# One layer's next table moved out of the edge loop into whole passes, and a quarter of the outer products moved from ScalarE to VectorE

**Trace summary.** One profiled execution on the slowest core, in us unless ns is written; L12 is line 12 of the kernel. 1 busy time (PEld: TensorE's weight loads), 2 busy tenths in 40 slices (PEclk: granted clock), 3 DMA queues, 4 the chain that ended last, 5 costly groups with the idle time before them and its releaser, 6 DMA issues.

```text
span 5308.1 us, 114946 instructions
## 1 busy us (share of the span) xinstructions
PE 4124.1 (78%) x23018; PEld 2480.2 (47%) x23019; DVE 2826.7 (53%) x8099; ACT 2178.7 (41%) x7134; POOL 3391.3 (64%) x3399
## 2 busy tenths in 40 slices
PE   3888888886666666668888877788888878888888
PEld 1444444444444444446666643333434344444444
DVE  5566666654333333346666654555555444545554
ACT  1344444432222222246666653444444334444443
POOL 0777777765777777723333326777777657777776
PEclk9899898988888888889999978998898889999999
DMA  2222222222222222233333312222222222222222
GB/s 78 72 74 80 78 79 80 82 74 72 79 80 79 80 80 79 78 108 99 96 97 98 98 32 61 70 71 71 70 71 72 64 58 71 73 72 72 72 73 68
DMA packets 317443, 406.15 MB, mean 77 GB/s; under 512 B 124984, under 2 KB 228136, under 8 KB 317240
## 3 DMA queue, kind: packets, MB, share of 16 engines
q0 software_dynamic: 156288, 267.35, 17.8%
q1 hardware_dynamic: 155542, 135.00, 8.9%
q10 hardware_dynamic: 5538, 3.00, 0.3%
HBM read 319.26 MB, written 85.77 MB: 76 GB/s over the span
## 4 chain that ended last, share of the span: by engine, by line
POOL 17%; issue 16%; PE 9%; DMA 7%; DVE 3%; DVEq 2%; SPq 1%; ACT 1%; POOLq 1%; ACTq 0%
POOL gathered L641 14%; DMA gathered<-msgs 4%; DMA idx_slot<-in_src_t 2%; POOL aggT L681 2%; POOL aggT L674 2%; PE ps L1086 1%; PE ps L1252 1%; PE ps L1068 1%; PE ps L1283 1%; PE ps L1240 1%; PE ps L1079 1%; PE ps L1060 1%; PE ps L1054 1%; PE ps L1030 1%; ACT ebuf L939 0%
## 5 line engine op out<-in xcount | busy, mean ns | idle before, releaser
L641 POOL DMA_INDIRECT gathered<-table,idx_slot x2448 | 2340.4, 956 | 1031.4 <-issue 1006.0
L888 ACT ACTIVATE ebuf<-ps,mask_k 128x96 f32<-128x96 f32 (+1 forms) x3030 | 750.4, 339 | 956.2 <-PE ps L1079 938.4
L623 POOL DMA_INDIRECT msgs<-gathered,idx_slot x808 | 788.3, 976 | 290.2 <-issue 181.2
L1086 PE MATMUL ps<-ebuf 128*128 128x448 f32 (+1 forms) x1512 | 810.4, 620 | 188.6 <-DVE ebuf L1747 76.0
L1771 DVE TENSOR_TENSOR ebuf<-ps,gathered 128x256 f32<-128x256 f32 x606 | 256.6, 423 | 982.4 <-POOLq L639 827.5
L1068 PE MATMUL ps<-w,hidT 64*128 64x192 f32 (+1 forms) x4872 | 722.6, 360 | 6.1 <-ACT hidT L760 4.9
L1068 PEld LDWEIGHTS ps<-w,hidT 64*128 64x128 f32 (+1 forms) x4872 | 538.3, 197 | 349.7 <-issue 257.8
L1776 DVE TENSOR_TENSOR ebuf<-ps,gathered 128x384 f32<-128x384 f32 x1212 | 612.3, 546 | 0.0
L1079 PE MATMUL ps<-ebuf 128*32 128x320 f32 x4848 | 458.9, 451 | 188.3 <-DVE ebuf L1781 188.3
L1060 PE MATMUL ps<-attr,w 128*128 128x256 f32 (+1 forms) x1224 | 517.7, 506 | 38.2 <-DMA attr<-in_a8T 14.7
L674 POOL TENSOR_TENSOR aggT<-x_all,conv_all 128x1024 f32 x75 | 141.4, 1914 | 575.8 <-DVEq L1559 562.5
(11 more groups left out here) (355 smaller groups left out, 5172.8 us busy)
## 6 DMA issues: line engine op xcount, KB each, us to landing
gathered<-msgs SPq DMA_DIRECT2D x244, 322.0 KB, 3.0
gathered<-table,idx_slot POOLq DMA_INDIRECT x2448
ebuf<-table SPq DMA_DIRECT2D x202, 75.0 KB, 1.9
msgs<-gathered,idx_slot POOLq DMA_INDIRECT x808, 2.4
table<-aggT SPq DMA_DIRECT2D x20, 400.0 KB
attr<-in_a16T SPq DMA_DIRECT2D x408, 16.0 KB
attr<-in_a8T SPq DMA_DIRECT2D x408, 8.0 KB
table<-row_out SPq DMA_DIRECT2D x75, 80.0 KB, 1.6
```

Of the source, the lines that this page charges most:

```text
L623: pool.indirect_dma_start(msgs[:, :], bass.IndirectOffsetOnAxis(ap=idx_slot[:, s0:s0 + 1], axis=0), gathered[:, h, j, :], None).then_inc(q ...
L641: pool.indirect_dma_start(gathered[:, h, j, 0:D], None, table[l][:, :], bass.IndirectOffsetOnAxis(ap=idx_slot[:, h * BT + j:h * BT + j + 1 ...
L888: last = nc.scalar.activation(stage[:, a, c1:c1 + V * m].rearrange("p (m c) -> p m c", c=V), win_chunks[:, c0:c0 + step * (m - 1) + 1:step ...
L1086: mm(ps_node[:, 0:wagg], s2[:, a, :], stage[:, a, 0:wagg], start=False, stop=False)\
```

**Starting point.**

| what | before |
|---|---|
| median of 3 runs | 5315.75 us (5309.81 to 5315.89) |
| profiled execution, its own time | 5309.81 us |
| span of the profile | 5308.1 us |
| mean granted TensorE clock | 0.903 |
| PE busy | 4124.1 us, 78% |
| POOL (GpSimd) busy | 3391.3 us, 64% |
| DVE (VectorE) busy | 2826.7 us, 53% |
| ACT (ScalarE) busy | 2178.7 us, 41% |
| of it the outer products, L939, 1600 instructions | 384.5 us |
| a VectorE product of 128x1024 in `update`, L1528 | 1.22 us |

**Reference program.**

```python
# layer 1 (of _L1_gnn_ref)
agg = jax.ops.segment_sum(msg, row, num_segments=n)
a0, a1 = agg[:, :64], agg[:, 64:].reshape(n, 32, 3)
xs, xv = node_features[:, :64], node_features[:, 64:].reshape(n, 32, 3)
u0 = jnp.einsum('nu,nv,uvw->nw', xs, a0, Wu_ss) * INV64 + jnp.einsum('nui,nvi,uvw->nw', xv, a1, Wu_vv) * (INV_SQRT3 * INV32)
u1 = jnp.einsum('nu,nvi,uvw->nwi', xs, a1, Wu_sv) * INV_SQRT2048 + jnp.einsum('nui,nv,uvw->nwi', xv, a0, Wu_vs) * INV_SQRT2048
...
# between the layers
x = _layernorm(x + _L0_gnn_ref(...), axis=-1)
x = _layernorm(x + _L1_gnn_ref(...), axis=-1)
x = _layernorm(x + _L2_gnn_ref(...), axis=-1)
x = _layernorm(x + _L3_gnn_ref(...), axis=-1)
```

**Modification.** It has two parts. HEADS loses layer 0: its edge loop no longer normalises, multiplies and stores the first 20 blocks, and the `publish` behind it has five rounds in place of one. In the block stage of layer 1 the first of the four parts of `zs` is made by VectorE, in one instruction of 128x1024, ahead of its `read`, and ScalarE makes the other three with 48 instructions in place of 64. Two waits on `ax` are dropped or moved.

```diff
-HEADS = (0, 2)
+HEADS = (2,)
...
                         pool.wait_ge(z["read"], b + 2)
-                        held()
-                        pool.wait_ge(z["ax"], b + 2)
                         held()
...
                         act.wait_ge(z["zT_ps"], b * NG + 8)
                         act.sem_inc(go, 1)
-                        for p in range(4):
+                        for p in (1, 2, 3):
                             for u in range(16):
                                 last = nc.scalar.activation(
...
                             if q % 2 == 0:
-                                pe.wait_ge(z["z_a"], b * 4 + q // 2 + 1)
+                                if q == 0:
+                                    pe.wait_ge(z["z_s"], b + 1)
+                                else:
+                                    pe.wait_ge(z["z_a"], b * 3 + q // 2)
...
                 def read(b):
                     n, base = source_regs(dve, b)
-                    dve.wait_ge(z["ax"], b + 1)
                     v.tensor_scalar(node_id[:, :], iota[:, :], blk128[:, ds(b, 1)], None, ALU.add).then_inc(z["nid"], 1)
...
+                def outer(b):
+                    dve.wait_ge(z["ax"], b + 2)
+                    for p in range(1):
+
+                        dve.wait_ge(z["zT_ps"], b * NG + 2 * p + 2)
+                        v.tensor_tensor(zs[:, p, :].rearrange("p (u v) -> p u v", v=S),
+                                        cols(x_all, b, 16 * p, 16).unsqueeze(2).broadcast_to([P, 16, S]),
+                                        cols(conv_all, b, 0, S).unsqueeze(1).broadcast_to([P, 16, S]), ALU.mult)\
+                            .then_inc(z["z_s"], 1)
...
                 with dve.Fori(1, NB) as b:
+                    outer(b - 1)
                     read(b)
                     dve.sem_inc(z["read"], 1)
                     update(b - 1)
+                outer(NB - 1)
                 dve.sem_inc(z["read"], 1)
                 update(NB - 1)
```

More of the change, by code:

```diff
@@ L328, in gnn_kernel @@
         psem["stored"] = [sem(f"p_stored{k}") for k in range(U)]
-        bsem = {n: sem("b_" + n) for n in ("nid", "agg_ps", "ax", "acc", "out", "axT_ps", "axT", "y_ps", "y_used", "z_a", "z_v", "read", "zT_ps", "zT",
+        bsem = {n: sem("b_" + n) for n in ("nid", "agg_ps", "ax", "acc", "out", "axT_ps", "axT", "y_ps", "y_used", "z_s", "z_a", "z_v", "read", "zT_ps", "zT",
                                            "z_mm", "done")}
```

**Forecast.** GpSimd's gathers were taken to pace layer 0's edge loop, and the added publish rounds to run in series. 5315.75 - 10 (loop) + 66 (rounds) - 4 (ScalarE) + 9 (VectorE's product) = 5377 us, range 5352 to 5402.

**Effect.** The kernel now needs 0.98% more time.

The changed kernel took 5367.04 us in the median of 5 runs (5355.65 to 5371.09), against 5315.07 us of the kernel before beside it: a ratio of 1.0098, 95% interval 1.0084 to 1.0111, 52 us slower. In a second pairing, both kernels on one chip, it took 5368.53 us against 5331.56 us: 1.0071, interval 1.0054 to 1.0088, 38 us slower. It is slower beyond doubt; how much is 38 to 52 us.

The account below looks back on a forecast made before the run.

Parts of the forecast that it names:

- The price of a round: Publish behind layer 0: one round took 17.1 us, so four more at 16.5 us cost 66 us.
- The reason given for rounds in series: Publish behind layer 0: the next round's first VectorE instruction waits for the rows of the last round's last copy.
- The pacer of the edge loop: Layer 0's edge loop: GpSimd's 640 gathers in 840 us set its pace; TensorE's table work at block ends hardly shows.
- The size of the loop's gain: Layer 0's edge loop: removing table work gives back 0.6 us per block, about 10 us over 20 blocks.
- VectorE's new product: Layer 1's block stage: about 1.2 us ahead of read, mostly hidden in idle time; a third exposed, 9 us over 24 blocks.
- ScalarE's saving: Layer 1's block stage: 16 instructions fewer, 0.24 us each, shorten only the last block, by 4 us.
- the three smaller terms: Edge loop of layer 0, 10 us back; ScalarE's last block, 4 us back; VectorE's product in layer 1, 9 us lost.
- The strongest rival in the forecast: Layer 0's edge loop: table work caused half of GpSimd's 217.7 us idle, 109 us back, 5278 us; chance of faster 0.04.

**Why the prediction was right.**

The forecast was 5377 us, 61 us slower, in a range of 5352 to 5402 us; measured were 5367 us, 52 us slower, and 38 us slower in a second pairing, which is near the range's lower end. The main cause is the one named. The change moves the making of layer 1's table for 20 of 25 blocks out of the edge loop of layer 0, where it was mostly hidden behind GpSimd's gathers, into four more rounds of publish between two barriers, where nothing else runs. Moving the table work alone made the kernel 46 us slower. With the four rounds left out, their work undone, the changed kernel was 29 us faster than the kernel before. The main mechanism was right. The size was too high, by 9 us against the first pairing and by 23 us against the second, and that the first came so near was in part luck, as the last point below tells.

- The price of a round was forecast from the one round of before: 17.1 us, of which 16.5 us were to come again, 66 us for four. In the trace after the change the rounds start 16.5, 17.1, 17.0 and 17.0 us apart, and the stretch grew by 67.8 us (66.6 us in the second pair of traces). The price held; by the medians it is 67 to 81 us. The reason given for rounds in series, that the next one waits for ScalarE's last copy of the round, did not. The third round's first instruction on VectorE starts at 1226.90 us, before that copy, of 0.34 us from 1226.66 us, has ended, and 0.2 us behind VectorE's own last instruction of the second round, which had waited for TensorE:

```profile
1226.05 0.66 DVE L1486 TENSOR_SCALAR ebuf<-ps 128x480 f32<-128x480 f32 x1 [1.76 <-PE ps L1024]
1226.66 0.34 ACT L745 ACTIVATE x_all<-xs 128x160 f32 x1
```

  In this trace the rounds follow each other by the order of VectorE's own instructions: the next round's come behind that one.
- The pacer of the edge loop was to be GpSimd, so that taking TensorE's table work out of 20 block ends would give back little. That held: the trace before has some 80 us of this work, 4 us per block, and the loop gave back 20 to 22 us. The test from the other side agrees: with the four products of each of the 20 block ends done twice, 60 us more of TensorE's time, the kernel was 6 us slower (0 to 13), and its loop 15 us longer by the trace. The gathers run on at 1.25 us each, 0.95 us busy and 0.30 us between, while TensorE is late at a block's end. The Trainium skill, DMA: Bandwidth & Descriptors, section SWDGE vs HWDGE vs iDMA, says that GpSimd itself computes the descriptors of the DMAs that it issues. The trace agrees as far as it goes: GpSimd is busy 0.95 us for each gather of 128 rows. The Trainium skill, Perfetto Trace Analysis, section DMA Instruction — SWDGE (GPSIMD), adds that the profiled time ends when the descriptors are made, not when the data have landed; so a row of GpSimd at 1.25 us per gather is the pace of issue.
- The size of the loop's gain was forecast at 10 us and was 20 to 22 us. This is the term that was mis-sized most. It was worked out from two pairs of blocks, 80.9 us without table work and 82.1 us with it. After the change the same two pairs took 82.5 and 83.2 us, with no table work in either, so the difference had nothing to say on it. That 10 came out of it, and not 0 or 30, was luck. The gaps between GpSimd's gathers had the answer: 0.30 us each but for twenty, and these twenty held 22.7 us more. All of that went with the table work. Half of it was one wait of 11.92 us, for which the sum had no term: the store of the table's last hidden part stood in SyncE's queue ahead of the last indices, and waited for the rows of TensorE and ScalarE. The forecast had read all idle time on issue as GpSimd's own, and this wait stands under issue too. How the other half divides between TensorE's part of the table work and that of VectorE and ScalarE, which went with it, no run separates.
- VectorE's new product was expected to hide for the most part in 1.7 us of idle issue ahead of each block's read, with a third of its 1.2 us exposed, 9 us in all (by its own figures 9.8). From the start of the last instruction of one block's update to the next read's first instruction the traces have 2.07 us before and 2.35 us after, on average, 0.28 us more 24 times, 6.7 us. That is a fifth. In the run with only the table work moved, where this product was not, it was 2.20 us, so as little as 3.6 us may be the product's. The timeline of VectorE in one block before the change:

```profile
2606.36 0.33 DVE L1553 BATCH_NORM_STATS2 stats<-x_all  x1
2608.42 0.29 DVE L1510 TENSOR_SCALAR node_id<-iota,blk 128x128 f32<-128x128 f32 x1 [1.73 <-issue]
```

  and after it:

```profile
2669.78 0.33 DVE L1563 BATCH_NORM_STATS2 stats<-x_all  x1
2670.56 1.23 DVE L1529 TENSOR_TENSOR ebuf<-x_all,conv_all 128x1024 f32 x1 [0.46 <-issue]
2672.11 0.29 DVE L1510 TENSOR_SCALAR node_id<-iota,blk 128x128 f32<-128x128 f32 x1 [0.32 <-issue]
```

  By the code VectorE's sequencer loads two registers for the next read in that gap; that it does so while the engine multiplies is what the shorter gap suggests. The Trainium skill, Perfetto Trace Analysis, section DVE / Act Engine Instruction (TENSOR_ADD, Activation, etc), has the sequencer free for the next instruction as soon as one is pushed into the wait queue. This trace agrees: 1.23 us of work went in, and the gap as a whole grew by 0.27 us.
- ScalarE's saving was put at 4 us, one block's worth, as it waits for TensorE's sum in every other. It was 8 to 10 us, two blocks' worth. The read of the last block is short, 6.6 us, so ScalarE's products of the block before it, which run beside it, were last there too. The timeline of ScalarE before the change:

```profile
3075.03 15.39 ACT L939 ACTIVATE ebuf<-conv_all,x_all 128x64 f32 x64
...
3090.47 0.21 ACT L923 ACTIVATE xs<-ps 128x64 f32<-128x64 f32 x1
```

  It takes TensorE's sum at 3090.47 us, right behind its own products, where in each of the 24 blocks before it waited. After the change the products take 11.57 us in place of 15.39, and twice these 3.8 us are 7.6 us. The moved product alone made the kernel 7 us faster (1 to 13), which is what about 4 us more in the periods and 8 to 10 us less at the end leave, within its interval.
- The errors of the three smaller terms all went the same way. The sum of the terms as measured is 67 - 21 - 9 + 4 = 41 us, where 61 us had been forecast; the 4 is what the 24 periods of the block stage differed by in the second pair of traces. The second pairing's 38 us agree with that sum. The first pairing's 52 us are above it, and no term of the forecast accounts for the rest. What the traces show of it is that the kernel before was quick there: its 24 periods took 795.3 us, where all seven other traces have 805 to 813 us, with or without the change, and the difference to its own second trace is VectorE's wait for the messages' DMA, 158.0 and 170.7 us. That all five timed executions of that pairing were as quick in this stage is likely, and not shown. The 7 to 8 us at the start that both pairs of traces show are not explained by the change (below).

The strongest rival in the forecast was that the table work, and not GpSimd's own issue, caused half of the 217.7 us of idle time before the gathers between 350 and 1190 us, with 5278 us as the outcome. It is refuted: 197.7 us of it stayed when all of the table work was gone, at 0.30 us for each of 649 gathers. It was right in kind for the other tenth.

**What to carry to other kernels.**

Work that hides behind a pacing engine costs its full time once it is moved to a place where nothing else runs: price the new place by its own chain (here 17 us per round of five blocks, 67 us), and the old one by the pacer's waits. Take the gap that the pacer has between nearly all of its instructions, here 0.30 us, and sum what the longer ones have above it: here 22.7 us, and the loop gave back 20 to 22. The name that a profile gives to a wait is a weaker guide, as most of these stood under issue. Look for the one long wait as well, not only for the mean: a store that waits in an in-order queue ahead of the pacer's next indices held the pacer for 11.92 us. A difference between a few periods of one trace is noise until the same periods differ in a trace where the cause is absent, and a long idle gap on issue ahead of a chain is a place to try for an instruction that is shorter: here one of 1.23 us in a gap of 1.73 us cost 0.27 us.

**What the runs showed of the hardware.**

A stage that the change doesn't touch differed in length, and in its granted clock. The publish ahead of layer 0 is the same code in all kernels. TensorE in 101 to 118 us of the kernel before, busy time, instructions, granted clock as a share of 2.4 GHz, DMA share and GB/s:

```profile
101.00:118.00 17.00, 13.58 (x65) 1.00 0.20 61
```

and of the kernel after:

```profile
101.00:118.00 17.00, 14.88 (x45) 0.55 0.11 34
```

At nearly half the clock, 1.2 in place of 2.4 GHz for nine tenths of this window, TensorE got 45 instructions done in place of 65, and the first gather came at 136.4 us in place of 128.4 us. The Trainium skill, TensorE: Matmul & The Clock Gate, section Part 1: The HAM clock gate, has two levels of this clock, 1.2 and 2.4 GHz, and says that where it changes varies from run to run for the same kernel; the traces agree, with 128.4 and 133.3 us to the first gather in two traces of the unchanged kernel. In all eight traces, in order of the granted clock in this window (1.00, 1.00, 0.90, 0.77, 0.61, 0.55, 0.54, 0.50), the first gather came at 128.4, 128.6, 133.3, 132.4, 137.6, 136.4, 136.4 and 140.6 us. The first four are those with all outer products on ScalarE, and the last four those with the moved product, one of which also fills a table at the start. Whether that is chance or has a cause in the change stays open.

GpSimd's gather is longer beside VectorE's running sum over the counts. In the trace of the kernel before, while VectorE ran it over 832 columns (L1729, TENSOR_TENSOR_SCAN, 1.89 us from 610.47 us), two gathers took 1.29 and 1.56 us where their neighbours took 0.95 us:

```profile
608.70 0.95 POOL L641 DMA_INDIRECT gathered<-table,idx_slot  x1 [0.30 <-issue]
609.95 1.29 POOL L641 DMA_INDIRECT gathered<-table,idx_slot  x1 [0.30 <-issue]
611.55 1.56 POOL L641 DMA_INDIRECT gathered<-table,idx_slot  x1 [0.30 <-issue]
613.42 0.97 POOL L641 DMA_INDIRECT gathered<-table,idx_slot  x1 [0.30 <-issue]
```

It is so all through the edge loop of layer 0: the 50 gathers that overlap one of its 25 scans took 1.35 us on average, and the other 766 took 0.95 us; of these only one took more than 1.1 us. The 25 gathers that overlap one of the two products of 832 columns behind the scan (L1732 and L1734), and not the scan, took 0.94 to 0.97 us. That they overlap is what the trace shows; no run took that work away to prove the link.
